# Rotated copies of x0: from a doubled scratch in DRAM, or from the repeated x0 in SBUF

## Chip, cores and metric

One core of one Trainium2 chip. The metric is the device time of one execution in microseconds, as the median of several runs. All arithmetic is in float32.

## What is computed

Three layers of a recommender block (compressed interactions of features). The input x0 has B = 2048 samples, M = 32 features and D = 16 entries per feature; W has the shapes (32, 32, 64) and twice (32, 64, 64).

```
xk = x0
for W in (W0, W1, W2):
    xk = relu(einsum('bmd,bhd,mhk->bkd', x0, xk, W))
    outs.append(sum(xk, axis=2))          # over d
return concatenate(outs, axis=1)          # (2048, 192)
```

## The kernel before

**Columns and pairs.** The 2048 x 16 = 32768 columns (sample, d) are worked in 32 pairs (`NPAIR`) of 1024 columns (`PAIRW`), two blocks of 512 each. A period is two pairs and has six stages (`STAGES`): (0,0) layer 0 of the even pair, (2,-1) layer 2 of the odd pair of the period before, (0,1) layer 0 of the odd pair, (1,0), (1,1) and (2,0). The stages are called k = 0 to 5 in this order; the first period has no k = 1.

**Products by rotation.** All products x0[m] * xk[h] are needed. The partitions hold four copies (q = 0 to 3) of 32 rows of xk, and SBUF holds x0 rotated: partition 32q + r of rotation a is row (r + 4a + q) mod 32 of x0. With A = 8 values of a this gives all 32 rotations. So a product tile is one elementwise multiply of a rotation with the broadcast xk: VectorE makes the `zv` tiles (line 346), GpSimd the `zp` tiles (line 294), each mostly for two rotations. TensorE multiplies each with its weights into `acc` (line 528), in the order of `PE_ORDER`. A layer-0 stage needs rotations 0 to 4 only (20 matmul records), a stage of layer 1 or 2 needs all eight, for both halves of xk (64 records): 3 tiles per stage come from GpSimd and 5 from VectorE.

**ScalarE** applies relu to `acc` (line 389), spreads the result over the four q copies (line 403, into `half1` for GpSimd and into `xk0` for VectorE), copies `half1` into PSUM (line 431), and for layer 0 copies `x0rep` into `xk0` (line 444). `x0rep` is x0 repeated four times over the partitions, in two slots by the parity of the pair.

**The rotated copies** lie in `x0rot`, three slots (`NX`) of 8 rotations by 1024 columns on 128 partitions. A window of 32 rows that wraps around must be read from something doubled. Therefore SyncE first makes a scratch `x0_twice` in DRAM, x0 stacked on itself (`make_twice`, line 195), in five parts: pair 0, pair 1, and three parts of ten pairs. `load_pair` then makes for each pair 4 transfers into `x0rep` (line 199) and 20 into `x0rot` (line 210), one for each q and each group of rotations in `LOADS`. Each writes 32 partitions, and 4 KB per rotation to each of them.

**Order on SyncE's queue.** All transfers are issued by SyncE, in order: part 0 of the scratch, x0rep of pair 0, the weights of layer 0, group 0 of pair 0, part 1, the rest of what layer 0 of pair 0 needs, then pair 1, weights, the remaining rotations; then part 2, a wait on it (line 233), pair 2, parts 3 and 4, a wait on part 3 (line 238), and pair 3. From there `next_pair(p)` waits until pair p-2 has been copied out of its `x0rep` slot and until VectorE and GpSimd have read the last of pair p-3 (layer 2, stage k = 5 of the period for an odd p, k = 1 for an even p), and issues the 24 transfers of pair p. `twice_made` are the semaphores of the scratch.

Of the kernel before, what the change touches and what calls it, by code (L numbers as in the profile page):

```python
# [20 lines left out]
B, M, D, K = 2048, 32, 16, 64  # L21
Q = 4
BLK = 512
PAIRW = 2 * BLK
NPAIR = B * D // PAIRW
BB = BLK // D
A = M // Q
A0 = 5
# [3 lines left out]
NX = 3  # L32
NZV, NZP = 3, 4
CH = 2
LOADS = [(0, 1), (2, 3), (4,), (5,), (6, 7)]
POOL_CH = 3
VEC_CH = 5
# [40 lines left out]
def big_ord(k):  # L78

    return {1: -1, 3: 0, 4: 1, 5: 2}[k]  # L80


def vec_ord(tc, k):

    if tc == NPERIOD:
        return -VEC_CH
    return VEC_START[k] - (0 if tc == 0 and k == 0 else 5)


def vec_made(w, k, chunks):  # L90

    return w.n(VEC_ALL, vec_ord(w.tc, k) + chunks)


def pool_made(w, k, chunks=POOL_CH):

    return w.n(4 * POOL_CH, POOL_CH * big_ord(k) + chunks)


def loads_of(w, rotations, times):  # L100

    for g, rots in enumerate(LOADS):
        if set(rots) & set(rotations):
            n = 16 * Q
            yield g, n * times if w.u is None else w.u * (n * 6 // NX) + n * times


# [13 lines left out]
def build(nc, xt, w0, w0t, w1, w2, out):  # L121
    f32 = mybir.dt.float32
# [3 lines left out]
    N = NPAIR * PAIRW  # L126

    ctx = ExitStack()
    with ctx:
        def sb(name, shape):  # L130
            return ctx.enter_context(nc.sbuf_tensor(name, shape, f32))
# [4 lines left out]
        def sem(name):  # L136
            return ctx.enter_context(nc.semaphore(name))


        twice = nc.dram_tensor("x0_twice", (2 * M, N), f32).ap()  # L140

        x0rot = sb("x0rot", [128, NX, A, PAIRW])
        x0rep = sb("x0rep", [128, 2, PAIRW])
# [4 lines left out]
        w0_sb = sb("w0_sb", [128, A0, K])  # L148
        w0t_sb = sb("w0t_sb", [128, A0, K])
        w_sb = {1: sb("w1_sb", [128, A, 2, K]), 2: sb("w2_sb", [128, A, 2, K])}  # L150
# [9 lines left out]
        w0_zeroed = sem("w0_zeroed")  # L160
        w0_landed = sem("w0_landed")
        w12_landed = {1: sem("w1_landed"), 2: sem("w2_landed")}
        w0_summed = sem("w0_summed")
        twice_made = [sem(f"twice_made{i}") for i in range(5)]
        x_landed = [[sem(f"x_landed{s}_{g}") for g in range(len(LOADS))] for s in range(NX)]
        rep_landed = [sem(f"rep_landed{i}") for i in range(2)]
        xk0_ready = [sem(f"xk0_ready{i}") for i in range(2)]
        xk1_ready = sem("xk1_ready")
        gates_passed = sem("gates_passed")
        half1_ready = sem("half1_ready")  # L170
        zv_ready, zv_used = sem("zv_ready"), sem("zv_used")
        zp_ready, zp_used = sem("zp_ready"), sem("zp_used")
# [7 lines left out]
        def turned(g):  # L180

            return xk0[0][:, BLK * (g % 2):BLK * (g % 2) + 3 * 128]

        block = ctx.enter_context(nc.Block())


        @block.sync
        def _(sp):

            cuts = [0, 1, 2, 12, 22, 32]  # L190

            def make_twice(i):
                lo, hi = cuts[i] * PAIRW, cuts[i + 1] * PAIRW
                for copy in range(2):
                    sp.dma_start(twice[M * copy:M * copy + M, lo:hi], xt[:, lo:hi]).then_inc(twice_made[i], 16)  # L195

            def load_rep(cols, parity):
                for q in range(Q):
                    sp.dma_start(x0rep[M * q:M * q + M, parity, :], xt[:, cols]).then_inc(rep_landed[parity], 16)  # L199

            def load_pair(p, slot, parity, rep=True, groups=range(len(LOADS))):
                cols = bass.ds(p * PAIRW, PAIRW)
                if rep:
                    load_rep(cols, parity)
                for g in groups:
                    a0, na = LOADS[g][0], len(LOADS[g])
                    for q in range(Q):
                        window = twice[Q * a0 + q:Q * a0 + q + M, cols]
                        src = bass.AP(tensor=window.tensor, offset=window.offset, ap=[[N, M], [Q * N, na], [1, PAIRW]])
                        sp.dma_start(x0rot[M * q:M * q + M, slot, a0:a0 + na, :], src).then_inc(x_landed[slot][g], 16)  # L210

            make_twice(0)
            load_rep(bass.ds(0, PAIRW), 0)

            sp.wait_ge(w0_zeroed, 2)
            sp.dma_start(w0_sb[:, 0:4, :], w0[:, 0:4, :]).then_inc(w0_landed, 16)
            sp.dma_start(w0_sb[0:32, 4, :], w0[0:32, 4, :]).then_inc(w0_landed, 16)
            sp.dma_start(w0t_sb[32:128, 0, :], w0t[32:128, 0, :]).then_inc(w0_landed, 16)
            sp.dma_start(w0t_sb[:, 1:4, :], w0t[:, 1:4, :]).then_inc(w0_landed, 16)
            sp.wait_ge(twice_made[0], 32)  # L220

            load_pair(0, 0, 0, rep=False, groups=[0])
            make_twice(1)
            load_pair(0, 0, 0, rep=False, groups=[1, 2])
            sp.wait_ge(twice_made[1], 32)
            load_pair(1, 1, 1, groups=[0])
            sp.dma_start(w_sb[1][:], w1).then_inc(w12_landed[1], 16)
            load_pair(1, 1, 1, rep=False, groups=[1, 2])
            load_pair(0, 0, 0, rep=False, groups=[3, 4])
            load_pair(1, 1, 1, rep=False, groups=[3, 4])  # L230
            sp.dma_start(w_sb[2][:], w2).then_inc(w12_landed[2], 16)  # L231
            make_twice(2)
            sp.wait_ge(twice_made[2], 32)
            sp.wait_ge(xk0_ready[0], 1)
            load_pair(2, 2, 0)
            make_twice(3)
            make_twice(4)
            sp.wait_ge(twice_made[3], 32)

            def next_pair(p, u=None):  # L240
                k, t = (5, (p - 3) // 2) if (p - 3) % 2 == 0 else (1, (p - 2) // 2)
                copied = When((p - 2) // 2, u).n(3, (p - 2) % 2 + 1)
                read_vec, read_pool = vec_made(When(t, u), k, VEC_CH), pool_made(When(t, u), k)

                sp.wait_ge(xk0_ready[0], copied)
                sp.sem_inc(gates_passed, 1)
                sp.wait_ge(zv_ready, read_vec)
                sp.sem_inc(gates_passed, 1)
                sp.wait_ge(zp_ready, read_pool)
                sp.sem_inc(gates_passed, 1)  # L250
                sp.wait_ge(twice_made[4], 32)
                load_pair(p if u is None else u * 6 + p, p % NX, p % 2)

            next_pair(3)
            with sp.Fori(0, 4) as u:
                for i in range(6):
                    next_pair(4 + i, u)
            for p in range(28, NPAIR):
                next_pair(p)


            dst = out.rearrange("(blk g p) c -> p blk g c", blk=2, p=128)
            for blk in range(2):
                sp.wait_ge(out_copied, 2 * EARLY)
                sp.dma_start(dst[:, blk, 0:EARLY], rows[:, blk, 0:EARLY]).then_inc(out_stored, 16)
            sp.wait_ge(out_copied, 2 * GROUPS)
            sp.dma_start(dst[:, :, EARLY], rows[:, :, EARLY]).then_inc(out_stored, 16)
            sp.wait_ge(out_stored, 3 * 16)
# [103 lines left out]
        def _(act):  # L372
# [75 lines left out]
            def period(w):  # L448
                first = w.tc == 0
                before = When(w.tc - 1, w.u)  # L450
                if not first:
                    fill_half1(w, 1)
                fill_x0(w, 0)
                if not first:
                    fill_xk0(w, 1)
                    relu(before, 5)
                    fill_xk1(w, 1)
                if first:
                    fill_x0(w, 2)
                relu(w, 0)  # L460
                if not first:
                    fill_x0(w, 2)
                if first:
                    fill_xk0(w, 3)
                fill_half1(w, 3)
                if not first:
                    fill_xk0(w, 3)
                fill_xk1(w, 3)
                if not first:
                    relu(w, 1)  # L470
                relu(w, 2)
                fill_half1(w, 4)
                fill_xk0(w, 4)
                fill_xk1(w, 4)
                relu(w, 3)
                fill_half1(w, 5)
                fill_xk0(w, 5)
                fill_xk1(w, 5)
                relu(w, 4)

            period(When(0))
            with act.Fori(0, TRIPS) as u:
                for j in range(PER_TRIP):
# [109 lines left out]
```

## Time and profile before

| | |
|---|---|
| median of 3 runs | 1077.61 us (1074.85 to 1078.28) |
| the profiled execution | 1077.22 us, its span 1075.4 us |
| TensorE busy | 1032.9 us (96%) |
| VectorE busy | 944.0 us (88%) |
| GpSimd busy | 872.9 us (81%) |
| ScalarE busy | 780.5 us (73%) |
| DMA queue of SyncE | 162.32 MB, 65.0% of 16 engines |
| HBM | 160.69 MB read, 9.96 MB written |
| mean granted TensorE clock | 0.988 |

The time of the execution is 1.8 us more than the span, which runs from the first to the last instruction. The busy shares are means over the whole span; the stretches at the beginning and at the end differ from the middle.

### The profile page before, as it was taken

To read this page: it belongs to the slowest core of one execution; us is meant where nothing else is said; L and a number is where in the kernel's file an instruction comes from. 1 tells how busy PE (TensorE), PEld (TensorE's weight loads), DVE (VectorE), ACT (ScalarE), POOL (GpSimd) and SP (SyncE) were. 2 spreads that over 40 slices of the span, in tenths; PEclk is the share of its full clock that TensorE was granted. 3 is DMA by queue.
4 is the path that set the end of the run, shared out by engine and by line. 5 is a ranking of instruction groups with operands and counts; after the bars stand their busy time and mean duration, and the time that the engine had idled before them with its cause. 6 is when DMAs were issued, how large, how long until landed. Compare 5 with 4: busy or idle time off the path is not lost.

```text
span 1075.4 us, 15902 instructions
## 1 busy us (share of the span) xinstructions
PE 1032.9 (96%) x4760; PEld 340.3 (32%) x4760; DVE 944.0 (88%) x513; ACT 780.5 (73%) x1329; POOL 872.9 (81%) x200
## 2 busy tenths in 40 slices
PE   2797999999999999999999999999999999999997
PEld 0232233333333333333333333333333333333332
DVE  2796989898998989989998998989899898989974
ACT  2774777778778787877768786777877778787772
POOL 0793996978789697887978789698878969788792
PEclk9799999999999999999999999999999999999998
DMA  9988949296592938749294782939569193864201
GB/s 213 278 226 263 229 103 235 48 216 137 128 221 53 230 76 195 158 94 222 58 228 105 166 187 66 219 69 224 129 139 214 40 231 82 202 151 113 64 1 59
DMA packets 52537, 163.29 MB, mean 152 GB/s; under 512 B 12720, under 2 KB 15024, under 8 KB 52272
## 3 DMA queue, kind: packets, MB, share of 16 engines
q1 hardware_dynamic: 52464, 162.32, 65.0%
q8 instruction: 46, 0.75, 0.3%
q14 instruction: 27, 0.22, 0.1%
HBM read 160.69 MB, written 9.96 MB: 159 GB/s over the span
## 4 chain that ended last, share of the span: by engine, by line
PE 86%; DMA 6%; SPq 3%; ACT 2%; issue 1%; DVE 1%; ACTq 0%; DVEq 0%
PE acc L528 86%; DMA x_twice<-xt 5%; SPq L210 2%; DVE zv L346 1%; ACT xk L403 1%; ACT half L403 1%; SPq L199 1%; SPq L195 0%; PE xk L554 0%; DMA x0rep<-xt 0%; ACT act_sb L389 0%; SPq L231 0%; DVE sums L322 0%; ACT xk L431 0%; ACT xk L444 0%
## 5 line engine op out<-in xcount | busy, mean ns | idle before, releaser
L294 POOL TENSOR_TENSOR zp<-x0rot,half 128x2048 f32<-128x2048 f32 x192 | 871.8, 4575 | 181.3 <-ACT half L403 180.2
L346 DVE TENSOR_TENSOR zv<-x0rot,xk 128x2048 f32<-128x2048 f32 (+1 forms) x416 | 893.7, 2198 | 112.4 <-ACT xk L403 62.0
L528 PE MATMUL acc<-zv,w_sb 128*64 128x512 f32 x3200 | 730.0, 599 | 38.1 <-DVE zv L346 36.8
L528 PEld LDWEIGHTS acc<-zv,w_sb 128*64 128x64 f32 x3200 | 227.4, 138 | 506.5 <-issue 424.8
L528 PE MATMUL acc<-zp,w_sb 128*64 128x512 f32 x1536 | 362.5, 593 | 0.0
L403 ACT COPY xk<-act_sb 32x512 f32<-32x512 f32 x512 | 297.3, 581 | 67.6 <-DVE zv L346 61.5
L403 ACT COPY half<-act_sb 32x512 f32<-32x512 f32 x512 | 315.5, 616 | 8.0 <-ACT act_sb L389 0.9
L389 ACT ACTIVATE act_sb<-acc 128x512 f32<-128x512 f32 x96 | 57.4, 598 | 171.6 <-PE acc L528 171.2
L528 PEld LDWEIGHTS acc<-zp,w_sb 128*64 128x64 f32 x1536 | 109.9, 137 | 219.1 <-issue 215.9
L431 ACT COPY xk<-half 128x512 f32<-128x512 f32 x128 | 70.9, 587 | 1.6
L322 DVE TENSOR_REDUCE sums<-act_sb 128x512 f32 (+1 forms) x96 | 65.1, 678 | 7.9 <-ACT act_sb L389 7.9
L444 ACT COPY xk<-x0rep 128x512 f32<-128x512 f32 x64 | 35.4, 588 | 32.3 <-DMA x0rep<-xt 32.0
L496 ACT COPY rows<-xk 128x192 f32<-128x192 f32 x16 | 4.1, 327 | 10.6 <-PE xk L554 10.5
L314 DVE TENSOR_TENSOR w_sb<-w_sb,w0t_sb 128x320 f32<-128x320 f32 x1 | 0.5, 493 | 7.5 <-DMA w0t_sb<-w0t 7.5
L554 PE MATMUL xk<-ident,sums 128*128 128x128 f32 x24 | 4.4, 320 | 1.5 <-issue 1.5
L554 PEld LDWEIGHTS xk<-ident,sums 128*128 128x128 f32 x24 | 3.0, 161 | 6.2 <-issue 6.2
L444 ACT ACT_TABLE_LOAD x1 | 1.3, 1283 | 0.7 <-PEq L587 0.7
L277 POOL TENSOR_SCALAR_AFFINE_SELECT ident<-ident 128x128 f32<-128x128 f32 x1 | 0.3, 294 | 0.2 <-POOL ident L275 0.2
L273 POOL MEMSET w_sb<- 128x64 f32 x1 | 0.2, 152 | 0.3 <-POOLq L587 0.3
L274 POOL MEMSET w0t_sb<- 128x320 f32 x1 | 0.4, 365 | 0.0
L587 POOL MEMSET const-float32-0.0<- 128x1 f32 x1 | 0.1, 98 | 0.2 <-issue 0.2
L275 POOL MEMSET ident<- 128x128 f32 x1 | 0.2, 206 | 0.0
(3 smaller groups left out, 0.3 us busy)
## 6 DMA issues: line engine op xcount, KB each, us to landing
x0rot<-x_twice SPq DMA_DIRECT2D x384, 256.0 KB, 8.4
x0rot<-x_twice SPq DMA_DIRECT2D x256, 128.0 KB, 8.7
x0rep<-xt SPq DMA_DIRECT2D x128, 128.0 KB, 2.8
x_twice<-xt SPq DMA_DIRECT2D x6, 1280.0 KB, 23.1
out<-rows SPq DMA_DIRECT2D x2, 672.0 KB, 4.4
w_sb<-w SPq DMA_DIRECT2D x2, 512.0 KB, 17.1
x_twice<-xt SPq DMA_DIRECT2D x4, 128.0 KB, 3.8
out<-rows SPq DMA_DIRECT2D x1, 192.0 KB, 2.0
```

What stands on the lines that cost most here:

```text
L199: sp.dma_start(x0rep[M * q:M * q + M, parity, :], xt[:, cols]).then_inc(rep_landed[parity], 16)
L210: sp.dma_start(x0rot[M * q:M * q + M, slot, a0:a0 + na, :], src).then_inc(x_landed[slot][g], 16)
L294: i = nc.gpsimd.tensor_tensor(zp[:, zi], x0rot[:, slot, CH * c:CH * c + CH, :], half1[:, o % 2, :].unsqueeze(1).to_broadcast([128, CH, PAI ...
L322: nc.vector.tensor_reduce(sums[:, layer, bass.ds(col, BB)], act_sb[:, k % 2, :].rearrange("p (b d) -> p b d", d=D), axis=AX.X, op=ALU.add) ...
L346: i = nc.vector.tensor_tensor(zv[:, z % NZV, 0:na], x0rot[:, slot, a:a + na, :], xk[:, :].unsqueeze(1).to_broadcast([128, na, PAIRW]), ALU ...
L389: nc.scalar.activation(act_sb[:, k % 2, :], acc[k % 2][:, :], ACT.Relu).then_inc(act_ready[k % 2], 1)
L403: last = nc.scalar.copy(dst[32 * q:32 * q + 32, BLK * blk:BLK * blk + BLK], act_sb[row:row + 32, parity, :])
L431: last = nc.scalar.copy(xk1[:, BLK * blk:BLK * blk + BLK], half1[:, o % 2, BLK * blk:BLK * blk + BLK])
L444: last = nc.scalar.copy(xk0[k % 2][:, BLK * blk:BLK * blk + BLK], x0rep[:, e, BLK * blk:BLK * blk + BLK])
L496: nc.scalar.copy(rows[:, blk, g].rearrange("p (l k) -> p l k", l=3), src[:, blk]).then_inc(out_copied, 1)
L528: last = nc.tensor.matmul(acc[k % 2][K * blk:K * blk + K, :], lhsT, z[:, i, BLK * blk:BLK * blk + BLK], start=first, stop=end)
L554: last = nc.tensor.transpose(turned(g)[:, 128 * layer:128 * layer + 128], sums[:, layer, 128 * g:128 * g + 128], ident[:])
```

## The change

The scratch in DRAM, its five parts and their semaphores go. A rotation is made by a transfer from SBUF to SBUF: `rotate` reads 32 rows of `x0rep` that begin at row 4a + q, and for q = 0 and 1 at 64 + 4a + q, so that the window never runs past partition 127. It makes one transfer per q and rotation, 32 for a pair in place of 20. Rotations may be issued only when the `x0rep` of the pair has landed, so `x0rep` of pair p + 1 is now loaded right behind the rotations of pair p (`next_rep`), once pair p-1, which had the same slot, has been copied out by ScalarE and once all of its rotations have landed. `next_pair(p)` waits for the readers of pair p-3 as before, and for `x0rep` of pair p. Half of the first pair's transfers and the weights of layer 0 are issued by ScalarE, ahead of its first copy. The counts in `loads_of` follow the number of transfers.

```diff
@@ loads_of
-            n = 16 * Q
+            n = 16 * Q * len(rots)
@@ build
-        twice = nc.dram_tensor("x0_twice", (2 * M, N), f32).ap()
-        twice_made = [sem(f"twice_made{i}") for i in range(5)]
+        def load_rep(eng, p, parity, qs=range(Q)):
+            for q in qs:
+                eng.dma_start(x0rep[M * q:M * q + M, parity, :], xt[:, bass.ds(p * PAIRW, PAIRW)]).then_inc(rep_landed[parity], 16)
+
+        def rotate(eng, slot, parity, a, qs=range(Q)):
+            g = next(g for g, rots in enumerate(LOADS) if a in rots)
+            for q in qs:
+                row = Q * a + q + (2 * M if q < 2 else 0)
+                eng.dma_start(x0rot[M * q:M * q + M, slot, a, :], x0rep[row:row + M, parity, :]).then_inc(x_landed[slot][g], 16)
@@ sync
-            make_twice(0)
-            load_rep(bass.ds(0, PAIRW), 0)
...
-            make_twice(2)
-            sp.wait_ge(twice_made[2], 32)
-            sp.wait_ge(xk0_ready[0], 1)
-            load_pair(2, 2, 0)
-            make_twice(3)
-            make_twice(4)
-            sp.wait_ge(twice_made[3], 32)
+            load_rep(sp, 0, 0, range(2))
+            sp.wait_ge(rep_landed[0], 16 * Q)
+            for a in range(A0):
+                rotate(sp, 0, 0, a, range(2))
+            load_rep(sp, 1, 1)
             sp.dma_start(w_sb[1][:], w1).then_inc(w12_landed[1], 16)
+            sp.wait_ge(rep_landed[1], 16 * Q)
+            for a in range(A0):
+                rotate(sp, 1, 1, a)
+            for p in range(2):
+                for a in range(A0, A):
+                    rotate(sp, p, p, a)
             sp.dma_start(w_sb[2][:], w2).then_inc(w12_landed[2], 16)
+            def next_rep(p, u=None):
+                sp.wait_ge(xk0_ready[0], When((p - 2) // 2, u).n(3, (p - 2) % 2 + 1))
+                sp.sem_inc(gates_passed, 1)
+                for g, rots in enumerate(LOADS):
+                    n = 16 * Q * len(rots)
+                    done = n * ((p - 2) // NX + 1)
+                    sp.wait_ge(x_landed[(p - 2) % NX][g], done if u is None else u * (n * 6 // NX) + done)
+                    sp.sem_inc(gates_passed, 1)
+                load_rep(sp, p if u is None else u * 6 + p, p % 2)
             def next_pair(p, u=None):
...
+                if p >= NX:
+                    sp.wait_ge(zv_ready, vec_made(When(t, u), k, VEC_CH))
+                    sp.sem_inc(gates_passed, 1)
+                    sp.wait_ge(zp_ready, pool_made(When(t, u), k))
+                    sp.sem_inc(gates_passed, 1)
+                landed = 16 * Q * (p // 2 + 1)
+                sp.wait_ge(rep_landed[p % 2], landed if u is None else u * (16 * Q * 3) + landed)
...
+                for a in range(A):
+                    rotate(sp, p % NX, p % 2, a)
+                if u is not None or p + 1 < NPAIR:
+                    next_rep(p + 1, u)
+            next_rep(2)
+            next_pair(2)
             next_pair(3)
@@ scalar, ahead of period(When(0))
+            load_rep(act, 0, 0, range(2, Q))
+            act.wait_ge(w0_zeroed, 2)
+            act.dma_start(w0_sb[:, 0:4, :], w0[:, 0:4, :]).then_inc(w0_landed, 16)
...
+            act.wait_ge(rep_landed[0], 16 * Q)
+            for a in range(A0):
+                rotate(act, 0, 0, a, range(2, Q))
```

## Rows read from the trace of the kernel before

**Rows 1.** The page: busy time by engine, chain by engine, busy slices

```profile
PE 1032.9 (96%) x4760; PEld 340.3 (32%) x4760; DVE 944.0 (88%) x513; ACT 780.5 (73%) x1329; POOL 872.9 (81%) x200
PE 86%; DMA 6%; SPq 3%; ACT 2%; issue 1%; DVE 1%; ACTq 0%; DVEq 0%
PE   2797999999999999999999999999999999999997
```

**Rows 2.** The chain that ended last: start, length, what (us)

```profile
31.29 26.79 DMA x_twice<-xt
...
71.66 24.39 DMA x_twice<-xt
97.37 3.19 DMA x0rep<-xt
...
115.78 359.37 PE acc L528 x1672
```

**Rows 3.** Busy time by stretch: start to end, length, engines, clock, DMA share, GB/s

```profile
0.00:101.20 101.20, 74.89 (x316) 23.33 (x316) 64.80 (x35) 51.45 (x87) 55.40 (x20) 0.93 0.93 247
...
30.00:45.00 15.00, 12.40 (x36) 3.42 (x38) 10.99 (x7) 8.38 (x15) 10.91 (x3) 0.59 1.04 231
45.00:101.20 56.20, 56.20 (x262) 18.12 (x258) 45.05 (x24) 33.42 (x58) 43.40 (x10) 1.00 0.90 266
...
500.00:1000.00 500.00, 499.14 (x2324) 165.01 (x2322) 461.65 (x251) 380.10 (x645) 426.12 (x95) 1.00 0.66 148
```

**Rows 4.** Timeline around 100 us: start, length, engine, line, operation, [idle before]

```profile
100.59 1.11 ACT L444 COPY xk<-x0rep 128x512 f32<-128x512 f32 x2 [12.50 <-DMA x0rep<-xt]
105.38 2.29 DVE L346 TENSOR_TENSOR zv<-x0rot,xk 128x2048 f32<-128x2048 f32 x1 [8.80 <-DMA x0rot<-x_twice]
107.72 3.29 PE L528 MATMUL acc<-zv,w_sb 128*64 128x512 f32 x8 [6.51 <-DVE zv L346]
112.44 2.79 PE L528 MATMUL acc<-zv,w_sb 128*64 128x512 f32 x12 [1.43 <-DVE zv L346]
115.78 1.94 PE L528 MATMUL acc<-zv,w_sb 128*64 128x512 f32 x8 [0.54 <-DVE zv L346]
```

**Rows 5.** Timeline of the first 35 us, SyncE's issues among it

```profile
0.74 1.28 ACT L444 ACT_TABLE_LOAD   x1 [0.74 <-PEq L587]
2.08 1.97 SPq L199 DMA_DIRECT2D x0rep<-xt  x4
...
6.65 1.11 ACT L444 COPY xk<-x0rep 128x512 f32<-128x512 f32 x2 [4.62 <-DMA x0rep<-xt]
12.98 2.29 DVE L346 TENSOR_TENSOR zv<-x0rot,xk 128x2048 f32<-128x2048 f32 x1 [4.98 <-DMA x0rot<-x_twice]
17.53 11.16 SPq L210 DMA_DIRECT2D x0rot<-x_twice  x24
23.64 0.59 ACT L389 ACTIVATE act_sb<-acc 128x512 f32<-128x512 f32 x1
33.81 5.62 DVE L346 TENSOR_TENSOR zv<-x0rot,xk 128x2048 f32<-128x2048 f32 x3 [3.48 <-DMA x0rot<-x_twice]
34.09 9.04 POOL L294 TENSOR_TENSOR zp<-x0rot,half 128x2048 f32<-128x2048 f32 x2 [32.23 <-ACT half L403]
```

**Rows 6.** Busy time by stretch while only x0rot and x0rep are being loaded

```profile
620.00:626.00 6.00, 6.00 (x30) 1.90 (x28) 5.73 (x5) 3.46 (x7) 6.00 (x2) 1.00 1.04 229
626.00:632.00 6.00, 6.00 (x30) 2.00 (x28) 6.00 (x3) 5.88 (x10) 2.64 (x2) 1.00 1.02 219
...
692.00:698.00 6.00, 6.00 (x30) 2.00 (x28) 6.00 (x4) 5.87 (x11) 2.58 (x2) 1.00 1.03 221
```

**Rows 7.** Timeline of the middle: SyncE's issues of one odd pair, VectorE's tiles

```profile
661.69 4.09 SPq L199 DMA_DIRECT2D x0rep<-xt  x4
665.87 11.08 SPq L210 DMA_DIRECT2D x0rot<-x_twice  x20
...
671.82 11.07 DVE L346 TENSOR_TENSOR zv<-x0rot,xk 128x2048 f32<-128x2048 f32 x5
683.40 3.41 DVE L346 TENSOR_TENSOR zv<-x0rot,xk 128x2048 f32<-128x2048 f32 x2
```

**Rows 8.** DMA rate in 40 slices of the first 60 us

```profile
GB/s 0 120 254 229 154 268 232 210 341 219 221 227 235 238 240 213 227 208 322 210 238 213 238 238 238 224 229 219 238 238 213 229 218 614 421 437 437 27 0 169
```

More of the change, by code:

```diff
@@ L188, in _ @@
         def _(sp):
[L190 to L210, printed above, removed]
@@ L212, in _ @@
-            make_twice(0)
-            load_rep(bass.ds(0, PAIRW), 0)
[L215 to L226, printed above, removed]
-            sp.dma_start(w_sb[1][:], w1).then_inc(w12_landed[1], 16)
-            load_pair(1, 1, 1, rep=False, groups=[1, 2])
-            load_pair(0, 0, 0, rep=False, groups=[3, 4])
-            load_pair(1, 1, 1, rep=False, groups=[3, 4])
-            sp.dma_start(w_sb[2][:], w2).then_inc(w12_landed[2], 16)
-            make_twice(2)
@@ L240, in next_pair @@
             def next_pair(p, u=None):
                 k, t = (5, (p - 3) // 2) if (p - 3) % 2 == 0 else (1, (p - 2) // 2)
-                copied = When((p - 2) // 2, u).n(3, (p - 2) % 2 + 1)
-                read_vec, read_pool = vec_made(When(t, u), k, VEC_CH), pool_made(When(t, u), k)
-                sp.wait_ge(xk0_ready[0], copied)
-                sp.sem_inc(gates_passed, 1)
-                sp.wait_ge(zv_ready, read_vec)
-                sp.sem_inc(gates_passed, 1)
-                sp.wait_ge(zp_ready, read_pool)
@@ L250, in next_pair @@
-                sp.sem_inc(gates_passed, 1)
-                sp.wait_ge(twice_made[4], 32)
-                load_pair(p if u is None else u * 6 + p, p % NX, p % 2)
+                if p >= NX:
[5 more added lines that the diff above has]
+                sp.wait_ge(rep_landed[p % 2], landed if u is None else u * (16 * Q * 3) + landed)
@@ L479, in period @@
                 relu(w, 4)
+            load_rep(act, 0, 0, range(2, Q))
+            act.wait_ge(w0_zeroed, 2)
+            act.dma_start(w0_sb[:, 0:4, :], w0[:, 0:4, :]).then_inc(w0_landed, 16)
+            act.dma_start(w0_sb[0:32, 4, :], w0[0:32, 4, :]).then_inc(w0_landed, 16)
+            act.dma_start(w0t_sb[32:128, 0, :], w0t[32:128, 0, :]).then_inc(w0_landed, 16)
+            act.dma_start(w0t_sb[:, 1:4, :], w0t[:, 1:4, :]).then_inc(w0_landed, 16)
+            act.wait_ge(rep_landed[0], 16 * Q)
+            for a in range(A0):
+                rotate(act, 0, 0, a, range(2, Q))
             period(When(0))
```

## Prediction

> **What bounds the kernel now.** I read the page first: TensorE is busy for 96% of the span and makes 86% of the chain, and only its slices at the very start are thin [rows 1]. Then the chain in order of time: from 115.78 us it is 1672 matmuls in 359.37 us without a stop, 0.2149 us each [rows 2]. The kernel has 4736 of them on the way to `acc`, so 1018 us of TensorE work. Then the stretches: between 500 and 1000 us TensorE is idle for 0.9 us of 500, while the 16 DMA engines are busy 66% of the time [rows 3]. So in the middle nothing can be gained, whatever the loads cost, and something can be lost only if the loads grow past their cover. What can be gained lies ahead of 115.78 us, where the chain is DMA on the scratch: 26.79 us for its part 2 and 24.39 us for parts 3 and 4 [rows 2].
>
> The account by TensorE's work: at 101.2 us it had done 316 records [rows 3], 67.9 us of work, so 33.3 us were lost. Until 115.78 it did 20 more (8 and 12, rows 4), 4.3 us in 14.6, so 10.3 us were lost. The remaining 4400 records are 945.6 us, and 14.1 us are left for the tail. 67.9 + 33.3 + 4.3 + 10.3 + 945.6 + 14.1 = 1075.5, against the span of 1075.4; the profiled execution took 1077.22, 0.4 under the median shown.
>
> **The second stall (10.3 us).** It is layer 0 of pair 3. ScalarE's copy of x0rep is 12.50 us late and VectorE's first tile 8.80 us late [rows 4], because SyncE could issue pair 3 only when parts of the scratch had landed at 96 us [rows 2]. With the scratch gone this wait goes. What is late next? Pair 3's slot is free when VectorE has read layer 2 of pair 0, which is what every odd pair waits for in the middle: there the loads start at 661.69; the last of VectorE's five tiles from 671.82 is the first of layer 0 that needs them, and begins near 681 [rows 7], 19 us later. No tile waits for them there. So I take the whole 10.3 us back. Lower bound of this term: 8 us, if the first TensorE records after the start of the stream come later than I think; upper bound 10.3.
>
> **The start.** Before: x0rep of pair 0 was issued until 4.05 us and ScalarE copied it at 6.65, so a landing takes 2.6 us; group 0 of the rotations came at 12.98, relu of stage 0 at 23.64, GpSimd's first tile at 34.09 [rows 5]. TensorE is busy without a gap from 45 to 101.2 at full clock [rows 3], so stage 3 (64 records; 212 follow until 101.2) ended at 101.2 - 212 x 0.2149 = 55.6 us.
>
> After, step by step. SyncE issues two x0rep transfers from 0.75, ScalarE two as well; SyncE's issues take 0.47 us each (24 in 11.16 us, rows 5), ScalarE's I take at the same, no row shows one. Landed at about 4.6. ScalarE issues four weight transfers meanwhile and ten rotations behind the wait: 4.6 + 10 x 0.47 = 9.3, then its first copy of 1.11 us, to 10.4, or 11.7 if the table load of 1.28 us [rows 5] falls in there too. That is behind its 6.65 of before, and it is queued work that the change puts in front; but the first tile of VectorE, at 12.98 before, then starts at 10.4 to 11.7.
>
> How fast do the rotations arrive? While only x0rot and x0rep are loaded, the engines are full at 219 to 229 GB/s [rows 6]; with 224 GB/s a transfer of 32 rows of 4 KB (0.131 MB) takes 0.585 us. I take this rate for SBUF to SBUF too: the destinations are the same 32 partitions, and source and destination lie in opposite halves of SBUF. If the two queues share one such rate, the 20 transfers of pair 0 need 11.7 us, until 18 us, stage 0 ends at 21, x0rep of pair 1 lands at 20, its first 20 rotations at 34, and stage 3 starts near 37 and ends at 51 to 52: 4 us gained. If the two queues, which write opposite halves, run beside each other at twice the rate (the engines reach 437 GB/s where they don't write SBUF, rows 8), pair 0 is in by 11, stage 0 ends at 19.5, pair 1 is in by 27, and GpSimd sets the pace. It begins 10.4 us behind relu as before (23.64 to 34.09), at 30; its first tile takes 4.5 us, TensorE needs it second, and 56 of 64 records follow: 34.5 + 12.0 = 46.5, 9 us gained. I take the middle, 6.5. The slow clock (0.59 between 30 and 45 us, rows 3) should come again while TensorE starts; in the second case it hides behind GpSimd.
>
> Behind that the first period must stay covered. Pair 2 is issued from about 45 us on, in by 70, and is needed near 76.
>
> Here the Trainium skill (SBUF — State Buffer, section on two DMAs for both halves) says that transfers from several queues to the two halves serialize, 6% better than one. By it the first case holds, the start gives 4 us and the time is 1063. The trace has only one queue and can't show it.
>
> Sum: 10.3 + 6.5 = 16.8, less 1 us for ScalarE and GpSimd pacing stages 4 and 5 (3 tiles of 4.5 us against a stage of 13.8) = 16 us. 1077.2 - 16 = 1061.
>
> **The middle.** A pair has 1018 / 32 = 31.8 us of TensorE work. Issues: 36 transfers instead of 24 at 0.47 (20 in 11.08 us is the slowest row, 0.55) are 17 to 20 us. Bytes: 4.19 MB at 224 GB/s is 18.7 us, x0rep 2.4 us, 21 in all as before. Both are covered by TensorE. For an odd pair, the 20 transfers that layer 0 needs are in 2 + 11.7 = 14 us behind the free slot, group 0 in 7, with 19 us there. x0rep now comes one pair early; its waits, five on landings, are for things 20 us old. Price: nothing while the rate holds; the cover ends at 4.19 MB / (31.8 - 2.4 us) = 143 GB/s. HBM is read for x0rep alone, 0.52 MB a pair, 17 MB in all plus the weights, and nothing waits for HBM.
>
> **Rivals.**
>
> *Reading and writing SBUF share one rate (slower, 0.11).* No row shows a transfer out of SBUF into SBUF. If each byte counts twice, the rotations run at 112 GB/s: 37.4 + 2.4 = 39.8 us a pair against 31.8, and DMA becomes the bound. 30 pairs x 8.0 = 240 us more, near 1300. It decides at 143 GB/s, 64% of the rate of the rows. Against it: opposite halves for source and destination. The engines themselves are not at their limit at 224 GB/s: while only the copy into the scratch is left, from 51 to 55 us, they move 421 to 437 GB/s [rows 8], and that copy too reads and writes one memory. At 130 GB/s it would be 34.7 a pair, near 1150. The Trainium skill (DMA: Bandwidth & Descriptors, section Bandwidth) gives 435 GB/s as the ceiling for SBUF to SBUF, above that for HBM; by it this rival would not come. No run here shows it yet.
>
> *The first gain is eaten by ScalarE's queue (within 0.3% or slower, 0.07).* Sixteen issues stand ahead of its first copy. At 1.5 us each instead of 0.47 the copy comes 16 us later, at 27, and everything behind it; 10.3 - 10 is then no change, near 1077. It decides at that price.
>
> *Only the second stall goes (0.10).* If wait, landing and issue cost at the start what the scratch of pair 0 cost, the start gives nothing: 1077.2 - 10.3 + 1 = 1068.
>
> *Nothing changes* can't be from cover alone: both scratch waits are in the chain.
>
> **Chances and range.** Forecast 0.72, around 1061, own range 1055 to 1066 (start 3 to 12 us, stall 8 to 10.3); only the second stall 0.10, slower by rate 0.11, ScalarE's queue 0.07. For 8 in 10 I need the forecast and the third rival: 1053 to 1070. What a measurement tells from no change is 0.3%, 3.2 us. Faster 0.83, same 0.05, slower 0.12.
>
> **What the profile would show.** Right: no idle on TensorE after about 45 us, the stall near 100 gone; first VectorE tile at 10 to 12 us, GpSimd's first at 29 to 32; the DMA share near 0.65 with some 220 GB/s while busy; HBM reads near 18 MB. Wrong: DMA busy near 100% in the middle with VectorE waiting for x0rot from DMA (rival 1); ScalarE's first copy after 15 us (rival 2).

## Result

The changed kernel takes 1062.5 us (median of 4 runs, 1061.58 to 1064.42), against 1076.93 us for the kernel before beside it: a ratio of 0.9865, 95% interval 0.9843 to 0.9888. It is 14.4 us faster. The profiled execution has a span of 1060.5 us, 14.9 under that of before.

The page after; the lines answer to [rows 1] (engines; chain; TensorE's slices), then the DMA issues:

```profile
PE 1028.4 (97%) x4760; PEld 339.8 (32%) x4760; DVE 944.2 (89%) x513; ACT 780.1 (74%) x1329; POOL 872.9 (82%) x200
PE 91%; ACT 2%; issue 2%; DVE 2%; SPq 2%; DMA 1%; ACTq 0%; DVEq 0%
PE   2899999999999999999999999999999999999997
...
x0rot<-x0rep SPq DMA_DIRECT2D x1014, 128.0 KB, 2.4
x0rep<-xt SPq DMA_DIRECT2D x126, 128.0 KB, 2.6
...
x0rot<-x0rep ACTq DMA_DIRECT2D x10, 128.0 KB, 4.4
```

The counts of instructions are the same as before. TensorE's busy time is 4.5 us shorter, at a mean granted clock of 0.994 in place of 0.988. DMA's part of the chain went from 6% to 1%. A rotation lands 2.4 us after its issue, where it was 8.4 to 8.7, as the page of the kernel before has it:

```profile
x0rot<-x_twice SPq DMA_DIRECT2D x384, 256.0 KB, 8.4
x0rot<-x_twice SPq DMA_DIRECT2D x256, 128.0 KB, 8.7
```

The chain in order of time, after (start, length, what), answering to [rows 2]:

```profile
13.93 5.06 DMA x0rep<-xt
...
30.90 2.30 DVE zv L332
33.24 236.85 PE acc L523 x1092
```

The stops of 26.79 and 24.39 us on the scratch are gone, and TensorE runs from 33.24 us on without a stop for want of data. Where the time went is read from the stretches, with the columns of [rows 3]:

```profile
0.00:101.20 101.20, 77.61 (x336) 24.80 (x336) 72.87 (x40) 63.21 (x106) 65.99 (x23) 0.95 0.79 199
...
30.00:45.00 15.00, 13.72 (x52) 4.04 (x50) 13.67 (x7) 11.54 (x20) 11.09 (x3) 0.75 0.84 207
...
500.00:1000.00 500.00, 498.87 (x2323) 164.89 (x2320) 462.73 (x253) 379.45 (x644) 426.52 (x94) 1.00 0.58 146
```

At 101.2 us TensorE has done 336 records where it had done 316: 20 x 0.2149 = 4.3 us gained by then. Those 336 are just what the kernel before had done at 115.78, after its second stall. So the rest of the account is 115.78 - 101.2 = 14.6 us in all, 4.3 at the start and 10.3 in the second stall, against 14.9 by the spans. The middle gained nothing.

Not all of this is waiting for data. In the second stall before, TensorE was idle for 6.51 + 1.43 + 0.54 = 8.5 us, and its 20 records took 3.29 + 2.79 = 6.1 us where 4.3 is the price at full clock [rows 4]: 1.8 us are the slow clock of its restart. At the start, the idle time until 101.2 us fell by 2.7 us (101.2 - 74.89 before, 101.2 - 77.61 after). The other 1.6 of the 4.3 us are again the clock, which was 0.59 between 30 and 45 us and is 0.75 now.

### The profile page after: what moved, and what is told of

Same layout as the page of the kernel before. It is cut to its first block, busy times and chain, and to the rows that moved or that the text cites. A ratio compares the mean times of both kernels' runs of the same rounds, so it can differ in the third digit from the quotient of the medians.

```text
span 1060.5 us, 15578 instructions
## 1 busy us (share of the span) xinstructions
PE 1028.4 (97%) x4760; PEld 339.8 (32%) x4760; DVE 944.2 (89%) x513; ACT 780.1 (74%) x1329; POOL 872.9 (82%) x200
## 4 chain that ended last, share of the span: by engine, by line
PE 91%; ACT 2%; issue 2%; DVE 2%; SPq 2%; DMA 1%; ACTq 0%; DVEq 0%
PE acc L523 91%; DVE zv L332 2%; SPq L190 1%; ACT half L389 1%; DMA x0rep<-xt 1%; ACT xk L389 1%; PE xk L549 0%; DMA x0rot<-x0rep 0%; ACT xk L430 0%; DVE sums L308 0%; SPq L184 0%; ACT act_sb L375 0%; ACTq L184 0%; DVEq L330 0%; ACT rows L491 0%
```

## Experiments

**Where the gain comes from.** The kernel before keeps its scratch, but part 2 holds only pairs 2 and 3, and the last and largest part stands behind the loads of those pairs (`part` is the part that `next_pair` waits for in `twice_made`; "..." marks lines left out):

```diff
-            cuts = [0, 1, 2, 12, 22, 32]
+            cuts = [0, 1, 2, 4, 12, 32]
...
             load_pair(2, 2, 0)
             make_twice(3)
-            make_twice(4)
-            sp.wait_ge(twice_made[3], 32)
...
-                sp.wait_ge(twice_made[4], 32)
+                sp.wait_ge(twice_made[part], 32)
...
-            next_pair(3)
+            next_pair(3, part=2)
+            make_twice(4)
```

> The kernel before, with DRAM scratch and loads from it, but with the scratch cut so that part 2 holds pairs 2 and 3 alone and the two large parts are issued behind the loads of pairs 2 and 3. Theory (the 10.3 us of the second stall were a wait on large parts of the scratch, not a matter of where the rotations come from): the stall near 100 us is gone, the time falls by 9 to 11 us to 1066 to 1068, between the two kernels, and the start up to 45 us is as before. Rival (the gain comes from less HBM and DMA traffic during the whole run): the traffic is the same as before, so the time stays within 3 us of 1077.

Measured: 1063.27 us, ratio 0.9882 (0.9864 to 0.99), against a bound of "within 3 us of 1077" for the rival. The stretch and the chain of this kernel:

```profile
0.00:101.20 101.20, 77.05 (x332) 27.53 (x334) 72.12 (x40) 63.21 (x106) 65.33 (x23) 0.97 0.96 244
...
38.58 422.99 PE acc L527 x1968
```

All rotations still come from DRAM, in the same 20 transfers that take over 8 us to land, and the time is that of the changed kernel within 1 us by the medians. It is 3 us better than I expected: at 101.2 us it has 332 records done, so 3.4 us are gained at the start too. These lines of TensorE, of the kernel before and then of this one, show where:

```profile
36.15 4.54 PE L528 MATMUL acc<-zv,w_sb 128*64 128x512 f32 x10 [2.60 <-DVE zv L346]
```

```profile
35.16 2.80 PE L527 MATMUL acc<-zv,w_sb 128*64 128x512 f32 x12 [2.18 <-DVE zv L345]
```

The second tile of pair 1 is worked 1.0 us earlier. The other 2.4 us come behind it, where the kernel before ran its matmuls at the slow clock (0.45 us each here, against 0.23). That the smaller part 2 is what spared this kernel the slow clock there is not shown: in both kernels it is issued near 30 us. For the second stall it is shown: it was a wait on the large parts of the scratch, and the change gains it by what it takes out of the way of pair 3, not by where it reads.

A second edit of the scratch kernel: 32 loads of one rotation per pair, in place of 20 (the order of the loads at the start stays).

```diff
-LOADS = [(0, 1), (2, 3), (4,), (5,), (6, 7)]
+LOADS = [(0,), (1,), (2,), (3,), (4,), (5,), (6,), (7,)]
```

> The kernel before with 32 loads of one rotation each per pair in place of 20, from the scratch in DRAM. Theory (the longer issue comes with a source in SBUF, not with the number or size of transfers): an issue stays at 0.32 us (0.43 at the start), landing near 8 us, and the time within 4 us of 1077, with a slightly later start. Rival: 32 transfers per pair from one queue cost 0.6 us each from any source.

Measured: 1074.92 us, ratio 0.9974 (0.9964 to 0.9983), inside the band. The landing was a miss: I expected some 8 us. This kernel's issues (count, shortest/median/longest in ns) and landing, two of its pairs, then the issues of the changed kernel:

```profile
L210 SPq DMA_DIRECT2D x0rot<-x_twice x1024: 310/316/1519, 6.0 to 995.2; - x171
...
x0rot<-x_twice SPq DMA_DIRECT2D x1024, 128.0 KB, 3.7
...
95.56 14.80 SPq L210 DMA_DIRECT2D x0rot<-x_twice  x32
...
169.92 17.50 SPq L210 DMA_DIRECT2D x0rot<-x_twice  x32
```

```profile
L190 SPq DMA_DIRECT2D x0rot<-x0rep x1014: 507/592/2472, 4.8 to 987.9; - x169
L190 ACTq DMA_DIRECT2D x0rot<-x0rep x10: 616/752/867, 4.8 to 11.9; - x10
```

The issue of the same 128 KB takes 0.316 us from DRAM and 0.592 from SBUF, by the medians. The number of transfers is not what makes it long. From one issue to the next the two are closer: 0.46 to 0.55 us here (14.80 and 17.50 for 32), 0.63 to 0.74 in the changed kernel (20.23 and 23.53 for 32, shown below). And most of the shorter landing doesn't come from the new source: 128 KB from DRAM land in 3.7 us when no 256 KB transfers stand among them.

Both edits of the scratch kernel together:

> Both edits of the scratch kernel together: small parts ahead of pairs 2 and 3, and 32 loads of one rotation each from the scratch in DRAM. Theory (the source of the rotations is indifferent; what counts is that nothing large stands ahead of pairs 2 and 3): the two gains, 13 us and 2.5 us, overlap in the start, and the time is 1060 to 1063, equal to the SBUF to SBUF kernel within 2 us. Rival (32 transfers per pair need the short landing of SBUF to SBUF, or there is a gain of that path that the scratch can't reach): 1064 or more.

Measured: 1064.13 us (1061.17 to 1066.03), ratio 0.9892 (0.9874 to 0.991), 1.1 us above the expected band and just inside the rival's. The interval overlaps that of the changed kernel. Adding single loads to small parts brought nothing that can be told.

**What an issue costs.** Every rotation in two halves of the columns, 64 transfers per pair (the counts that the waits compare with follow):

```diff
+                for h in (0, BLK):
+                    eng.dma_start(x0rot[M * q:M * q + M, slot, a, h:h + BLK], x0rep[row:row + M, parity, h:h + BLK]).then_inc(x_landed[slot][g], 16)
```

> The changed kernel with every rotation issued as two transfers of half the columns, 64 per pair in place of 32, the same bytes. Theory (an issue costs about 0.63 us whatever its size, and only TensorE's 31.8 us per pair hide it): 64 x 0.63 = 40.3 us of issuing per pair plus waits is over the cover, SyncE becomes the bound, and the time is 1062 + 31 x (42 to 45 - 31.8) = 1380 to 1470. Rival (the issue time is back-pressure of the bytes): no change, near 1062.

Measured: 1536.14 us, ratio 1.4274. SyncE's issues over one pair, and a stretch with the columns of [rows 3]:

```profile
505.24 41.56 SPq L191 DMA_DIRECT2D x0rot<-x0rep  x64
547.49 1.71 SPq L184 DMA_DIRECT2D x0rep<-xt  x4
551.53 42.23 SPq L191 DMA_DIRECT2D x0rot<-x0rep  x64
```

```profile
500.00:1000.00 500.00, 353.48 (x1516) 109.61 (x1510) 301.53 (x163) 254.82 (x431) 284.73 (x63) 0.85 0.39 102
```

An issue of half the bytes takes the same time: 41.56 / 64 = 0.65 us. DMA is busy only 39%, so it is not back-pressure. The time is 66 us above the band, and the pair is the reason: it takes 46.3 us here and 46.6 on average (26 pairs from 225.47 to 1437.67 us), above my 42 to 45. Of the 46.3, 41.6 are rotations, and in 4.7 SyncE issues x0rep of the next pair and waits until it has landed. By my own sum 46.6 us a pair give 1521; 15 us more stay open. The granted clock, 0.85 in this stretch, is another thing that I had left out. For the changed kernel this says what its SyncE needs for a pair. Its rotations of two pairs:

```profile
163.93 20.23 SPq L190 DMA_DIRECT2D x0rot<-x0rep  x32
...
648.00 23.53 SPq L190 DMA_DIRECT2D x0rot<-x0rep  x32
```

With the 4.7 these are 25 to 28 us (worked out) of TensorE's 31.8.

The windows all beginning at partition 64 or 0, so that the copies are not rotated:

```diff
-                row = Q * a + q + (2 * M if q < 2 else 0)
+                row = 2 * M if q < 2 else 0
```

> The changed kernel with every window beginning at partition 64 or 0 in place of 4a + q, so the copies are not rotated. Theory (the 0.59 us of an issue come with a source in SBUF): still 0.59 us each. Rival (they come from windows that start between port groups): the issue falls to the 0.32 to 0.43 us of a load from DRAM.

Measured in one run: 1061.51 us, median issue 0.591 us, landing 2.3. The start of the window is indifferent to the issue.

**Whether reading and writing SBUF share a rate.** Source and destination in the same half:

```diff
-                row = Q * a + q + (2 * M if q < 2 else 0)
+                row = Q * a + q + (2 * M if q >= 2 else 0)
```

> The changed kernel with each window read from the same half of SBUF as it is written to (the same data). Theory (issuing sets the pace of the rotations, 0.63 us each, and the engines have room): no change, within 3 us of 1062, and a landing of about 2.4 to 3 us. Rival (the opposite halves are what makes SBUF to SBUF fast; reading and writing share a port's rate): landing times grow to 8 us and more, DMA share in the middle rises from 0.58 to 0.9 or more, and if the rate falls under 143 GB/s the time rises past 1100.

Measured: 1061.39 us, ratio 0.9867 (0.9849 to 0.9886), landing 2.5 us, DMA share 0.59 between 500 and 1000 us. No difference. To take the issue out of the way, both layouts again with 20 transfers of 256 or 128 KB per pair; the second rotation of a 256 KB transfer is a copy of the first (`na` is the number of rotations of the transfer):

```diff
-                eng.dma_start(x0rot[M * q:M * q + M, slot, a, :], x0rep[row:row + M, parity, :]).then_inc(x_landed[slot][g], 16)
+                eng.dma_start(x0rot[M * q:M * q + M, slot, a:a + na, :],
+                              x0rep[row:row + M, parity, :].unsqueeze(1).to_broadcast([M, na, PAIRW])).then_inc(x_landed[slot][g], 16)
```

> The changed kernel with transfers of two rotations each as before the change (20 per pair, 256 or 128 KB), the second rotation a repeat of the first, so its data are wrong but the bytes are the same. Opposite halves. Issue is then no longer the limit (20 x 0.6 = 12 us for 4.19 MB asks for 350 GB/s). Theory: the burst is bound by the destination ports near 224 GB/s, DMA share near 1 in it. Rival: SBUF to SBUF is faster than a load, up to 350 GB/s; or slower, below 200.

> As the run with transfers of two rotations each, but source and destination in the same half of SBUF. Theory (reading and writing have a rate each): the same burst rate as with opposite halves. Rival (they share one): half of it.

Measured in one run each: 1063.71 and 1065.29 us. A burst with opposite halves (SyncE's issues, and a stretch inside it), then one in the same half:

```profile
609.53 17.24 SPq L193 DMA_DIRECT2D x0rot<-x0rep  x20
...
612.00:626.00 14.00, 14.00 (x68) 4.58 (x66) 12.59 (x8) 11.27 (x19) 10.64 (x3) 1.00 1.03 230
```

```profile
609.80 16.73 SPq L193 DMA_DIRECT2D x0rot<-x0rep  x20
...
612.00:626.00 14.00, 14.00 (x68) 4.64 (x66) 12.58 (x8) 11.28 (x19) 10.62 (x3) 1.00 1.02 227
```

With the engines full, SBUF to SBUF moves 227 to 230 GB/s in either layout, what the loads from DRAM moved [rows 6]. The issues now come 0.84 to 0.86 us apart, where the halved transfers came 0.65 apart; I read that as the engines holding SyncE back.

**The start.** All issues of the start on SyncE, none on ScalarE (its weights and its share of pair 0 move to SyncE's queue):

```diff
-            load_rep(sp, 0, 0, range(2))
+            load_rep(sp, 0, 0)
...
-                rotate(sp, 0, 0, a, range(2))
+                rotate(sp, 0, 0, a)
...
-            load_rep(act, 0, 0, range(2, Q))
...
-            for a in range(A0):
-                rotate(act, 0, 0, a, range(2, Q))
```

> The changed kernel with everything at the start issued by SyncE, nothing by ScalarE. Theory (the start is bound by issuing, 0.63 us per rotation): pair 0 needs 20 issues on one queue, so its last rotation lands near 22 us in place of 15, but ScalarE's first copy comes at 6 in place of 13.9; VectorE's first tile at 12 to 13, pair 1 later by 6 to 8 us than now, and the time is 3 to 7 us above the changed kernel, 1065 to 1069. Rival (ScalarE's queue in front of its copy costs more than it saves): 1058 to 1062.

Measured: 1064.42 us, ratio 0.9893 (0.9875 to 0.9911), just under the band and with an interval that overlaps that of the changed kernel. VectorE's first tile comes at 11.77, 3 us earlier, and TensorE takes up pair 1's second tile at 36.23, 3 us later. The kernel with the same half, whose start is that of the changed kernel, ran beside this one and took 1060.12 to 1063.45 us, all of it below the 1063.7 to 1065.67 here: giving ScalarE a share is worth some 3 us.

The layer-0 rotations of both pairs shared between the queues, x0rep of pair 1 issued first, ScalarE's copy earlier:

```diff
+            load_rep(sp, 1, 1)
             sp.wait_ge(rep_landed[0], 16 * Q)
...
+            for a, n in ((0, 2), (1, 2), (2, 4), (3, 2), (4, 4)):
+                rotate(sp, 0, 0, a, range(n))
+            sp.wait_ge(rep_landed[1], 16 * Q)
+            for a, n in ((0, 2), (1, 2), (2, 2), (3, 2), (4, 4)):
+                rotate(sp, 1, 1, a, range(n))
...
                 if first:
+                    rotate(act, 0, 0, 3, range(2, Q))
+                    act.wait_ge(rep_landed[1], 16 * Q)
+                    for a in range(4):
+                        rotate(act, 1, 1, a, range(2, Q))
...
-            for a in range(A0):
+            for a in (0, 1):
                 rotate(act, 0, 0, a, range(2, Q))
```

> The changed kernel with x0rep of pair 1 issued ahead of the rotations, ScalarE's first copy behind 4 of its rotations in place of 10, and the layer-0 rotations of pair 1 shared between the two queues. Theory (issuing and the wait for x0rep of pair 1 set the start): stage 2 is fed by 24 us in place of 33, GpSimd starts at 30 to 31 in place of 33.9, stage 3 ends 3 to 4 us earlier, the time is 1058 to 1059.5. Rival (the start is bound by the relu and copy chain of ScalarE, or by DMA rate with two queues at once): 1061 to 1063.

Measured: 1065.35 us, ratio 0.9897 (0.988 to 0.9914). A miss by 6 us. Its timeline (start, length, engine, line, operation, [idle before]) and a stretch:

```profile
22.80 1.22 DVE L332 TENSOR_TENSOR zv<-x0rot,xk 128x1024 f32<-128x1024 f32 x1 [2.46 <-DMA x0rot<-x0rep]
24.11 1.11 ACT L430 COPY xk<-x0rep 128x512 f32<-128x512 f32 x2 [14.12 <-DVE zv L332]
26.10 0.60 ACT L375 ACTIVATE act_sb<-acc 128x512 f32<-128x512 f32 x1 [0.88 <-PE acc L527]
36.56 13.51 POOL L280 TENSOR_TENSOR zp<-x0rot,half 128x2048 f32<-128x2048 f32 x3 [34.70 <-ACT half L389]
41.15 3.68 PE L527 MATMUL acc<-zp,w_sb 128*64 128x512 f32 x8 [5.09 <-POOL zp L280]
...
5.00:17.00 12.00, 2.33 (x6) 0.86 (x8) 2.78 (x2) 2.39 (x3) 0.00 (x0) 1.00 1.05 247
```

The engines are full with two queues, and at 247 GB/s, not twice the rate of one. So the transfers of pair 1 were let in ahead of the last rotation of pair 0, or so I read the rows; VectorE's third tile waited for it until 22.80, TensorE's last records of the stage and with them relu (26.10, in place of 23.45) waited for that tile, and GpSimd started 2.6 us later than in the changed kernel. TensorE waited 5.09 us for it. Feeding stage 2 sooner was worth nothing against that.

The same edit in smaller pieces. First x0rep of pair 1 alone moved ahead (`load_rep(sp, 1, 1)` behind that of pair 0, the weights of layer 1 behind the rotations):

> The changed kernel with one move: x0rep of pair 1 is issued behind that of pair 0, ahead of pair 0's rotations, and the weights of layer 1 behind pair 1's layer-0 rotations. Theory (the 4 to 5 us in which SyncE waits for x0rep of pair 1 lie on the path of the start): the rotations of pair 1 begin near 12 in place of 19.0, stage 2 is fed 4 to 6 us earlier, but GpSimd's first tile stays near 34, because relu of stage 0 is unmoved; stage 3 ends 2 to 3 us earlier and the time is 1059 to 1061. Rival (relu of stage 0 and GpSimd set the pace alone): 1062, no change.

Measured: 1062.86 us, ratio 0.9866 (0.9851 to 0.9881), a miss: it is the rival's no change. Pair 1's first two tiles come 3 to 4 us earlier (22.92 and 27.22), and TensorE then waits for GpSimd, which starts where it did:

```profile
33.74 18.11 POOL L280 TENSOR_TENSOR zp<-x0rot,half 128x2048 f32<-128x2048 f32 x4 [31.88 <-ACT half L389]
38.35 1.94 PE L523 MATMUL acc<-zp,w_sb 128*64 128x512 f32 x8 [2.57 <-POOL zp L280]
```

Then ScalarE's first copy behind four of its rotations as well:

```diff
                 if first:
+                    for a in range(2, A0):
+                        rotate(act, 0, 0, a, range(2, Q))
                     fill_x0(w, 2)
...
-            for a in range(A0):
+            for a in (0, 1):
                 rotate(act, 0, 0, a, range(2, Q))
```

> As the run with the early x0rep, and ScalarE's first copy behind 4 of its ten rotations in place of all ten. Theory: VectorE's first tile near 12 in place of 15.0, relu of stage 0 near 21 in place of 23.5, GpSimd at 31 to 32 in place of 33.9, the time 1057.5 to 1059.5. Rival (with both queues issuing, the rotations land at some 250 GB/s, 0.52 us each, and set the start): within 1 us of the run with the early x0rep.

Measured: 1060.68 us (1057.27 to 1062.9), ratio 0.9838 (0.9818 to 0.9858), the lowest of all, but 1.2 us over the expected band. VectorE's first tile comes at 12.02, relu at 21.45 and GpSimd at 31.91, all as expected:

```profile
21.45 0.60 ACT L375 ACTIVATE act_sb<-acc 128x512 f32<-128x512 f32 x1 [1.30 <-PE acc L525]
31.91 18.08 POOL L280 TENSOR_TENSOR zp<-x0rot,half 128x2048 f32<-128x2048 f32 x4 [30.05 <-DMA x0rot<-x0rep]
```

GpSimd is 2.0 us earlier than in the changed kernel, and the interval still overlaps, so whether the changed kernel is beaten stays open; the kernel before is.

## Why the prediction held, step by step

**The second stall, 10.3 us: right, and shown.** It is gone with the scratch, and it is gone just as well when the scratch stays and its large parts stand elsewhere.

**The start, 6.5 less 1: measured 4.3, by another way than I wrote.** The steps that failed are the prices of an issue. I took 0.47 us for SyncE and the same for ScalarE; a rotation out of SBUF costs 0.65 (44 in 28.55 us) and 0.77 (10 in 7.71 us). The changed kernel's timeline, answering to [rows 5]:

```profile
4.83 7.08 SPq L190 DMA_DIRECT2D x0rot<-x0rep  x10
4.84 7.71 ACTq L190 DMA_DIRECT2D x0rot<-x0rep  x10
12.57 1.28 ACT L430 ACT_TABLE_LOAD   x1 [12.57 <-issue]
13.87 1.11 ACT L430 COPY xk<-x0rep 128x512 f32<-128x512 f32 x2
15.01 5.62 DVE L332 TENSOR_TENSOR zv<-x0rot,xk 128x2048 f32<-128x2048 f32 x3 [8.49 <-ACT xk L430]
19.01 28.55 SPq L190 DMA_DIRECT2D x0rot<-x0rep  x44
23.45 0.60 ACT L375 ACTIVATE act_sb<-acc 128x512 f32<-128x512 f32 x1 [1.63 <-PE acc L523]
33.91 27.12 POOL L280 TENSOR_TENSOR zp<-x0rot,half 128x2048 f32<-128x2048 f32 x6 [32.05 <-ACT half L389]
```

ScalarE's copy ended at 14.98 and not by 11.7; 3.0 of the 3.3 us are its ten issues at 0.77 in place of 0.47. VectorE's first tile came at 15.01, later than the 12.98 of before, and relu and GpSimd's first tile where they were (23.64 and 34.09 before), not at 19.5 to 21 and 30. What did come earlier are pair 1's tiles: the second starts at 30.90 in place of 33.81, and stage 3 ends at 101.2 - (336 - 104) x 0.2149 = 51.3 us in place of 55.6. That is the price of my first case (4 us), though not by its reason. In that case the rate of the engines sets when the tiles come; here the engines were 84 to 85% busy from 15 to 45 us, and the tiles came when SyncE had issued them. And 2.7 of the 4.3 us are less waiting; the other 1.6 are the clock, for which my sum had no term. (By the sum the first case gives 1077.2 - 10.3 - 4 + 1 = 1064, not 1063.)

**The rate.** The 224 GB/s for SBUF to SBUF was right with the engines full. That two queues to opposite halves might run at twice the rate was wrong: 247 GB/s. What the Trainium skill says there (SBUF — State Buffer, on two DMAs for both halves) agrees: they serialize. Whether a second queue adds its 6% no run here shows: 247 stands against 227 to 230 in the middle, but also against 240 at the start of the kernel with the early x0rep (1.20 MB in 5 us from 19.5 us on, SyncE's queue alone, engines full).

**The middle: nothing, as predicted.** TensorE is idle 1.1 us of 500 where it was 0.9. The DMA share is 0.58, not 0.65. The same bytes keep the engines busy for less when they come in 128 KB transfers, from either source: 0.62 with single loads from DRAM, 0.64 to 0.65 with the 256 KB transfers out of SBUF. But the 17 to 20 us of issues that I set against the 31.8 were too few: SyncE needs 25 to 28 us with the wait for x0rep.

**The rivals.** A shared rate for reading and writing: refuted by the same half and by the full bursts, so the 435 GB/s that the Trainium skill gives (DMA: Bandwidth & Descriptors, Bandwidth) was the better guide to the sign, though with the engines full the transfers of the middle, 32 partitions each, moved 227 to 230. ScalarE's queue: the mechanism is there, at 0.77 us an issue and not the 1.5 from which it decides; it ate what the first tile had to gain. Only the second stall goes: near the truth at the head of the start (relu unmoved), but its 1068 is 5.5 us over the measured time.

## What to carry to other kernels

When a wait stands in the chain, ask first what is queued ahead of it: cutting the scratch differently gave 12.9 us, doing without it 14.4, and the two can't be told apart. A stall costs more than its idle time, since TensorE takes up work at the slow clock behind it (1.8 of the 10.3 us here). Price a DMA issue from rows with the same kind of source, and per queue: at the start, one transfer out of SBUF took 0.65 us of SyncE from issue to issue, one out of DRAM 0.47. And queueing later work on a second queue ahead of the last piece of the first stage costs more than it brings when that piece gates everything behind it.

## What was not expected of the hardware

The issue of a 128 KB transfer took 0.316 us in the loop from DRAM and 0.592 us from SBUF, the same for 64 KB (0.591) and for unshifted windows (0.591), and 0.752 us on ScalarE. A landing took 2.4 us in place of 8.4 to 8.7. With 256 KB per issue it was 5.1 out of SBUF, and with 128 KB per issue out of DRAM it was 3.7, so the size of the transfers in the queue counts for more than their source. Why an SBUF source makes the issue longer isn't settled by these runs.
